# A perceiver block's second cross-attention, taken from pairs of token tiles to single tiles, with operands split across halves of TensorE's array

## The diff under test

A pass now handles one token tile. The steps of tile t+1's projections, and the last steps of tile t-1, are placed between the score matmuls of tile t, and the loops over passes are written out. A step i handles one batch row, both of its head groups g. The key weights are stored without zeros: the two heads of a pair sit in rows 0 to 63 and 64 to 127 and write to two banks. The upper 64 of the 192 context dimensions are kept twice, on partitions 0 to 63 and 64 to 127, one copy for each head group. VectorE adds the mask (now broadcast to all partitions) while it takes the maximum and writes masked scores to SBUF; ScalarE's exponential reads those. The context sums come out transposed (context dimensions on partitions), so the transposes of sums are gone; the last key is subtracted from all other keys' values on VectorE ahead of them and is added back as a bias when the sums leave PSUM. The 64-wide part of the sums keeps its two key chunks apart in the two halves of the partitions; the value projection adds them, with its lower weights stored twice. The last tile's closing projections are placed inside the first part of the scan.

```diff
-        c_wq, c_wk, c_wv, c_wo, c_bo = w3(2, INNER), w3(H1, DC), w3(2, INNER), w3(4, D), w3(D)
+        c_wq, c_wk, c_wv, c_wo, c_bo = w3(2, INNER), w3(4, DC), w3(2, INNER), w3(4, D), w3(D)
...
+        def load_keys3(sp, t):
+            j = t % 2
+            sp.dma_start(cT1[j], I["ctx_T"][t, 0:P, :, :]).then_inc(keys_in[j], 16)
+            for g in range(2):
+                sp.dma_start(cT2[j][g * DC2:(g + 1) * DC2], I["ctx_T"][t, P:DC, :, :]).then_inc(keys_in[j], 16)
+        def load_mask3(sp, t):
+            sp.dma_start(view(mk3[t % 2], "p a b -> p (a b)"),
+                         mask_dram.rearrange("(t b) k -> t (b k)", b=BT)[t:t + 1, :].partition_broadcast(P)).then_inc(keys_in[t % 2], 16)
+        def load_values3(sp, t):
+            j = t % 2
+            sp.dma_start(cN[j].rearrange("p b c d -> p (b c) d")[:, :, 0:DC], I["ctx_N"][t]).then_inc(values_in[j], 16)
             sp.dma_start(view(cLb[j], "p a b -> p (a b)"),
-                         I["ctx_last"].rearrange("(t b) d -> t (b d)", b=BT)[bass.ds(t, 1), :].partition_broadcast(P)).then_inc(ctx_in[j], 16)
...
+            for t in range(2, NT):
+                sp.wait_ge(*PS3.after("sc3", t - 2))
+                sp.wait_ge(*VM3.after("m3_1", t - 2))
+                load_keys3(sp, t)
+                load_mask3(sp, t)
+                sp.wait_ge(*PV3.after("ov3", t - 2))
+                sp.wait_ge(*VK3.after("sub3", t - 2))
+                load_values3(sp, t)
 
...
+            def attn1_queries_keys(t):
+                act.wait_ge(*PP3.after("qk_lo", t))
+                for e in range(2):
+                    nc.scalar.mul(view(qlo3[t % 2], "p b (c e s) -> p e c b s", e=2, s=S)[:, e],
+                                  view(bank[6 + e], "p (c b s) -> p c b s", c=4, s=S), -HD1 ** -0.5).then_inc(AP3.done(f"lo_evac{e}"), 1)
+            def attn1_exp(t, i):
+                for g in range(2):
+                    u = 2 * (i % 2) + g
+                    act.wait_ge(*VM3.after(f"m{i}_{g}", t))
+                    nc.scalar.activation(pr3[u], pr3[u], ACT.Exp, bias=nmx3[:, u:u + 1], scale=-1.0,
+                                         accum_out=sm3[:, u:u + 1]).then_inc(AE3.done(f"e{i}_{g}"), 1)
...
+            def attn1_sums_scalar(t, i):
+                act.wait_ge(*PV3.after(f"ov{i}", t))
+                nc.scalar.activation(oT3[t % 2][:, 0, :, i * S:(i + 1) * S], view(bank[4][:, 0:PW], "p (h s) -> p h s", s=S),
+                                     ACT.Identity, bias=cl3[t % 2][:, i:i + 1]).then_inc(AV3.done(f"oT{i}"), 1)
...
+            def attn1_queries_keys(t):
+                dve.wait_ge(*PP3.after("qk_hi", t))
+                for e in range(2):
+                    nc.vector.tensor_scalar_mul(view(qhi3[t % 2], "p b (c e s) -> p e c b s", e=2, s=S)[:, e],
+                                                view(bank[6 + e][:, 0:PW], "p (c b s) -> p c b s", c=2, s=S),
+                                                -HD1 ** -0.5).then_inc(VP3.done(f"hi_evac{e}"), 1)
...
+            def attn1_max(t, i):
+                dve.wait_ge(*PS3.after(f"sc{i}", t))
+                if i >= 2:
+                    dve.wait_ge(*PR3.after(f"pt{i - 2}", t))
+                elif t:
+                    dve.wait_ge(*PR3.after(f"pt{i + 2}", t - 1))
+                for g in range(2):
+                    u = 2 * (i % 2) + g
+                    nc.vector.tensor_tensor_reduce(pr3[u], bank[g][:, 0:KEYS], mk3[t % 2][:, i, :], 1.0, -MASKED, ALU.add, ALU.min,
+                                                   accum_out=nmx3[:, u:u + 1]).then_inc(VM3.done(f"m{i}_{g}"), 1)
...
+            def attn1_less_last(t, i):
+                j = t % 2
+                if i == 0:
+                    dve.wait_ge(values_in[j], VALUES3 * (t // 2 + 1))
+                nc.vector.tensor_tensor(cN[j][:, i, :, 0:DC], cN[j][:, i, :, 0:DC], cLb[j][:, i, :].unsqueeze(1).broadcast_to((P, 2, DC)),
+                                        ALU.subtract).then_inc(VK3.done(f"sub{i}"), 1)
+            def attn1_sums_vector(t, i):
+                dve.wait_ge(*PV3.after(f"ov{i}", t))
+                dve.wait_ge(*VK3.after("half", t))
+                nc.vector.tensor_scalar_add(oT3[t % 2][:, 1, :, i * S:(i + 1) * S],
+                                            view(bank[5][:, 0:PW], "p (h s) -> p h s", s=S),
+                                            clh3[t % 2][:, i:i + 1]).then_inc(VV3.done(f"oT{i}"), 1)
...
+            def attn1_vector(t):
+                last = t == NT - 1
+                if t:
+                    attn1_probs(t - 1, 3)
+                attn1_last_key(t)
+                attn1_max(t, 0)
+                attn1_less_last(t, 0)
+                if t:
+                    attn1_sums_vector(t - 1, 2)
+                if last:
+                    scan_stats(0)
+                attn1_probs(t, 0)
+                attn1_max(t, 1)
+                attn1_less_last(t, 1)
+                if t:
...
+            def attn1_queries(t):
+                pe.wait_ge(*AP3.after("xnT", t))
+                if t > 2:
+                    pe.wait_ge(*VO3.after("bias", t - 3))
+                for o in range(4):
+                    for k in range(2):
+                        last = mm(bank[7][:, o * P:(o + 1) * P], c_wq[:, k, o * P:(o + 1) * P], xnT3[:, k, :], k == 0, k == 1)
+                last.then_inc(PP3.done("q"), 1)
+            def attn1_queries_keys(t, hi):
+                pe.wait_ge(*(AP3.after("lo_evac1", t) if hi else AP3.after("q_evac", t)))
                 for c in range(4):
+                    for e in range(2):
+                        w, q = c_wk[e * HD1:(e + 1) * HD1, c, :], q3[e * HD1:(e + 1) * HD1, c, :]
+                        if hi:
+                            last = mm(bank[6 + e][c // 2 * DC2:(c // 2 + 1) * DC2, c % 2 * P:(c % 2 + 1) * P], w[:, P:DC], q)
+                        else:
+                            last = mm(bank[6 + e][:, c * P:(c + 1) * P], w[:, 0:P], q)
+                last.then_inc(PP3.done("qk_hi" if hi else "qk_lo"), 1)
+            def attn1_scores(t, i):
+                j = t % 2
+                if i == 0:
+                    pe.wait_ge(*AP3.after("lo_evac1", t))
+                    pe.wait_ge(*VP3.after("hi_evac1", t))
+                    pe.wait_ge(keys_in[j], KEYS3 * (t // 2 + 1))
+                    pe.wait_ge(*VM3.after("m3_1", t - 1))
+                else:
+                    pe.wait_ge(*VM3.after(f"m{i - 1}_1", t))
+                for g in range(2):
+                    mm(bank[g][:, 0:KEYS], qlo3[j][:, i, g * P:(g + 1) * P], cT1[j][:, i, :], True, False)
+                for g in range(2):
+                    last = mm(bank[g][:, 0:KEYS], qhi3[j][g * DC2:(g + 1) * DC2, i, :], cT2[j][g * DC2:(g + 1) * DC2, i, :], False, True)
+                last.then_inc(PS3.done(f"sc{i}"), 1)
+            def attn1_probs_T(t, i):
+                pe.wait_ge(*VR3.after(f"n{i}_1", t))
+                if i >= 2:
+                    pe.wait_ge(*AR3.after(f"pT{i - 2}", t))
+                else:
+                    pe.wait_ge(*AR3.after(f"pT{i + 2}", t - 1))
+                for g in range(2):
+                    for c in range(2):
+                        last = nc.tensor.transpose(bank[2 + i % 2][:, c * PW + g * P:c * PW + (g + 1) * P],
+                                                   pr3[2 * (i % 2) + g][:, c * P:(c + 1) * P], ident)
+                last.then_inc(PR3.done(f"pt{i}"), 1)
+            def attn1_sums(t, i):
+                j = t % 2
+                pe.wait_ge(*AR3.after(f"pT{i}", t))
+                pe.wait_ge(*VK3.after(f"sub{i}", t))
+                for st in (AV3, VV3):
+                    pe.wait_ge(*(st.after(f"oT{i - 1}", t) if i else st.after("oT3", t - 1)))
+                for c in range(2):
+                    mm(bank[4][:, 0:PW], cN[j][:, i, c, 0:P], pT3[i % 2][:, c, :], c == 0, c == 1)
+                for c in range(2):
+                    last = mm(bank[5][c * DC2:(c + 1) * DC2, 0:PW], cN[j][:, i, c, P:DC], pT3[i % 2][:, c, :])
+                last.then_inc(PV3.done(f"ov{i}"), 1)
+            def attn1_values(t):
+                pe.wait_ge(*AV3.after("oT3", t))
+                pe.wait_ge(*VV3.after("oT3", t))
+                if t + 2 < NT:
+                    pe.wait_ge(*VP3.after("hi_evac0", t + 2))
+                for c in range(4):
+                    for k in range(2):
                         for e in range(2):
                             h = 2 * c + e
+                            last = mm(bank[6][e * HD1:(e + 1) * HD1, c * P:(c + 1) * P], c_wv[:, k, h * HD1:(h + 1) * HD1],
+                                      oT3[t % 2][:, k, h, :], k == 0, k == 1)
+                last.then_inc(PO3.done("o"), 1)
+            def attn1_out(t):
+                pe.wait_ge(*AO3.after("o_evac", t))
+                pe.wait_ge(*(VP3.after("hi_evac1", t + 2) if t + 2 < NT else VO3.after("bias", t - 1)))
+                for c in range(4):
```

(225 more changed lines are left out.)

267 lines of the change are left out of this document (69 added, 198 removed).

## The program it belongs to

```python
# x: (32, 32, 256), ctx_768: (32, 257, 192), mask: (32, 257)
def _L1_xattn_ref(x, context, mask, W_q, W_k, W_v, W_o, b_o):
    ...
    scale = DIM_HEAD ** (-0.5)
    q = (x @ W_q).reshape(b, n, HEADS, DIM_HEAD)
    k = (context @ W_k).reshape(b, j, HEADS, DIM_HEAD)
    v = (context @ W_v).reshape(b, j, HEADS, DIM_HEAD)
    sim = jnp.einsum('bihd,bjhd->bhij', q, k) * scale
    max_neg = -jnp.finfo(sim.dtype).max
    sim = jnp.where(mask[:, None, None, :], sim, max_neg)
    attn = jax.nn.softmax(sim, axis=-1)
    out = jnp.einsum('bhij,bjhd->bihd', attn, v).reshape(b, n, INNER)
    return out @ W_o + b_o
...
    x = x + _L1_xattn_ref(_layernorm(x, axis=-1), ctx_768, mask_BxS2_bk0, L1_xattn_W_q, L1_xattn_W_k, L1_xattn_W_v, L1_xattn_W_o, L1_xattn_b_o)
    x = x + _L1_attn_ref(_layernorm(x, axis=-1), L1_attn_ln_w, L1_attn_ln_b, L1_attn_in_proj_w, ...)
    x = x + _L1_ffn_ref(_layernorm(x, axis=-1), L1_ffn_w_gate, L1_ffn_w_up, L1_ffn_w_down)
```

## Where the time went without the edit

| | before |
|---|---|
| median of three runs | 702.89 us |
| the profiled execution | 706.87 us |
| its span | 705.2 us |
| TensorE matmul busy | 625.9 us (89%) |
| TensorE weight load busy | 454.3 us (64%) |
| VectorE busy | 336.6 us (48%) |
| ScalarE busy | 224.4 us (32%) |
| TensorE's share of the chain that ended last | 75% |
| mean granted TensorE clock | 0.949 |
| first and last row maximum of this cross-attention | 328.1 and 530.7 us |

### Its profile

The page is one execution under the profiler, slowest core; times in us unless marked ns, Lnnn a source line. Parts: engine busy times, 40 slices in busy tenths (PEclk is TensorE's granted clock), DMA queues, the critical chain, the costliest instruction groups (busy, mean ns, idle before and its releaser), DMA issues.

```text
span 705.2 us, 11578 instructions
## 1 busy us (share of the span) xinstructions
PE 625.9 (89%) x3864; PEld 454.3 (64%) x3864; DVE 336.6 (48%) x912; ACT 224.4 (32%) x511; POOL 55.1 (8%) x72
## 2 busy tenths in 40 slices
PE   3587878789989999969999999999999978979998
PEld 2354545446488998845865865785686454568886
DVE  2347566553231211234843862782594779452221
ACT  1162716353211111013433433432332655431111
POOL 1001010100400100230000000020010100100000
PEclk9899989987999999979999999999999988989999
DMA  9936089960229887044250061034000000000000
GB/s 258 305 78 164 27 249 383 292 154 1 74 79 354 283 305 282 31 153 141 62 164 0 0 164 60 0 112 112 1 0 1 1 0 2 1 3 0 17 15 31
DMA packets 54016, 76.87 MB, mean 109 GB/s; under 512 B 5429, under 2 KB 42646, under 8 KB 53982
## 3 DMA queue, kind: packets, MB, share of 16 engines
q1 hardware_dynamic: 52446, 72.23, 33.1%
q0 software_dynamic: 1536, 4.20, 1.7%
HBM read 68.26 MB, written 8.16 MB: 108 GB/s over the span
## 4 chain that ended last, share of the span: by engine, by line
PE 75%; DVE 7%; issue 7%; ACT 7%; POOL 2%; DMA 1%; POOLq 0%; DVEq 0%; SPq 0%; ACTq 0%
PE ps L1514 68%; PE ps L1819 2%; PE ps L1527 2%; PE ps L1836 2%; POOL big L640 1%; ACT L759 1%; DVE big L450 1%; ACT big L744 1%; PE ps L1918 1%; ACT big L874 1%; DVE big L1302 1%; DVE big L1368 1%; PE ps L1714 1%; ACT L717 1%; DVE big L1324 1%
## 5 line engine op out<-in xcount | busy, mean ns | idle before, releaser
L1514 PE MATMUL ps<-big 128*128 128x256 f32 (+12 forms) x3400 | 578.3, 356 | 30.9 <-ACT big L705 3.7
L1514 PEld LDWEIGHTS ps<-big 128*128 128x128 f32 (+6 forms) x3400 | 398.9, 178 | 176.2 <-issue 95.8
L835 ACT ACTIVATE big<-ps,big 128x257 f32<-128x257 f32 x64 | 30.5, 477 | 73.6 <-DVE big L1307 43.7
L1527 PE MATMUL ps<-big 128*128 128x128 f32 x80 | 16.6, 352 | 30.8 <-DVE big L450 23.0
L1201 DVE TENSOR_TENSOR big<-big,ps 128x512 f32<-128x512 f32 x16 | 11.0, 689 | 67.4 <-ACT big L801 67.4
L459 POOL TENSOR_TENSOR big<-big 128x2 f32<-128x2 f32 x20 | 14.3, 718 | 321.1 <-DVE big L443 318.1
L1302 DVE TENSOR_REDUCE big<-ps 128x1 f32<-128x257 f32 x64 | 27.1, 424 | 20.7 <-PE ps L1514 20.7
L1527 PEld LDWEIGHTS ps<-big 128*128 128x128 f32 x80 | 11.4, 172 | 37.1 <-DVE big L450 19.1
L699 ACT COPY big<-ps 128x512 f32<-128x512 f32 x20 | 11.7, 586 | 67.7 <-PE ps L1527 67.6
L1282 DVE TENSOR_SCALAR big<-ps 64x256 f32<-64x256 f32 x32 | 13.3, 417 | 38.8 <-ACT big L828 38.8
L1316 DVE SCALAR_TENSOR_TENSOR big<-big,ps 128x192 f32<-128x192 f32 x64 | 26.5, 415 | 4.5 <-PE ps L1514 3.8
(11 more groups left out here) (169 smaller groups left out, 453.2 us busy)
## 6 DMA issues: line engine op xcount, KB each, us to landing
big<-in_e_gu SPq DMA_DIRECT2D x16, 1024.0 KB, 6.5
big<-in_ctx_N SPq DMA_DIRECT2D x16, 768.0 KB
big<-in_ctx_T SPq DMA_DIRECT2D x16, 514.0 KB
big<-in_e_dn SPq DMA_DIRECT2D x16, 512.0 KB, 7.8
big<-in_ctx_T SPq DMA_DIRECT2D x16, 257.0 KB
big<-in_ctx_last SPq DMA_DIRECT2D x8, 384.0 KB
expert_in<-big SPq DMA_DIRECT2D x1, 2944.0 KB, 19.4
big<-expert_in SPq DMA_DIRECT2D x16, 128.0 KB, 6.2
```

Of the source, the lines that this page charges most:

```text
L835: nc.scalar.activation(pr3[s % 4], bank[s % 2][:, 0:KEYS], ACT.Exp, bias=nmx3[:, s % 4:s % 4 + 1], accum_out=sm3[:, s % 4:s % 4 + 1]).then ...
L1514: return nc.tensor.matmul(o, l, r, start=first, stop=last)
L1527: last = nc.tensor.transpose(bk[:, k * PW + j * P:k * PW + (j + 1) * P], rows[j][:, k * P:(k + 1) * P], ident)
```

## A guess before measuring

The prediction took TensorE to bound the kernel where the change acts. Its terms, 702.9 - 32 (tiles) - 5 (first projections) + 3 (last tile), gave 669; it predicted 668 us, with 652 to 685 holding it 8 times in 10.

## Measured

Change in run time: -5.9%.

The kernel takes 663.87 us (median of four runs, 658.72 to 671.51) against 703.26 beside it: a ratio of 0.9408, 95% interval 0.9344 to 0.9472 (the ratio is that of the mean times of fast runs; the 671.51 us run counts as slow and is not in it).

The account below looks back on a forecast made before the run.

Parts of the forecast that it names:

- TensorE stays the bound, VectorE off the path: In the attention, TensorE bounds the kernel, matmul upon matmul; VectorE has about 15 us of work a tile, off the path.
- What a half-array matmul costs: Key-weight and value projections: half-array matmuls overlap only in part (0.148 us against 0.217 at 256 columns), about 3.0 us each.
- Scores, sums and transposes, 3.5 us a step: An attention step, standing for two units: 0.87 + 0.65 + 0.44 + 1.5, about 3.5 us against 3.92 before.
- 1 us of waits a tile: Each attention tile: 1 us of waits added to 23.7 us of work.
- 5 us at the start: First projection block, 15.54 us, partly waited for the experts' sums; its successor needs only one tile, saving some 5 us.
- 3 us given back by the last tile: The last tile has no successor to fill its gaps and gives back about 3 us.
- Eight times the saving of a tile: Over all attention tiles: 4 us saved a tile, 32 us in all.
- The slow rival: Attention: halves don't overlap at N = 128, score banks stall 4 steps of over 7.2 us; about 710 us; slower: 0.04.

## Review

### Why the prediction was right in its sum and wrong in its parts

The main cause, outright: TensorE bounds this attention before and after. A tile takes 22.0 us instead of 28.7, because TensorE's list for it went from 26.6 to 22.0 us and because the 2.1 us a tile of waits beside that list are gone.

The list: of the 4.6 us, 3.4 are the key-weight products (4.8 to 1.4 us). Two heads now run side by side in the two row halves, where zeros had filled the array, and equal shapes stand together: the shape of the weights had changed 16 times in a pair's products, and the upper ones now add one change a tile, the lower ones none. Put alone into the kernel before, halves and order brought it from 704.0 to 687.2 us; with both heads read from one half, which leaves the odd heads' products out of the result and changes nothing else, it took 700.9 beside 702.9. The other 1.2 us are the difference of small gains and losses in the table's other rows, which no run took apart.

The waits: the next tile's projections stand between this tile's scores. Moved behind the tile, they took the kernel from 663.9 to 704.0 us. The shorter list and the interleaving are both needed, and what each is worth does not add up: without overlap in the key-weight products the new kernel lost 18 us, without the interleaving 40, and its whole gain is 39.

- **TensorE stays the bound, VectorE off the path**: right, but for the last tile. Pieces of matmul work fill a steady tile without a gap, and VectorE is busy for 12.9 of its 22.0 us (15 forecast).
- **What a half-array matmul costs**: the step that failed. I read 0.148 us an instruction from the value projection before (32 instructions in 4.74 us) as partial overlap and put key-weight and value products at about 3.0 us each; they measured 1.4 and 2.0. That projection alternated weights of 128 and 64 rows every four instructions, eight changes at 0.18 us: 16 times 0.213 us (a full instruction of 256 columns) for pairs side by side plus 1.4 are 4.8 us. By that count the overlap had been complete, and the changes of shape hid it. This was worth 2.6 us a tile.
- **Scores, sums and transposes, 3.5 us a step**: measured 3.15 + 0.51 = 3.66. I had left out that a step changes shape four times, 0.7 us at 0.17 to 0.18 each. The gain of this part was 1.0 us a tile and not 1.9.
- **1 us of waits a tile**: none came in four of five steady tiles, but only because of the schedule. With the next tile's projections moved behind the tile, a tile took 26.7 us at full clock and 28.7 on average, as much as before the change, and the kernel 704.0. I had priced that at 3 us a tile and 685 us: right for the waits on evacuations (3.3 us), too low for the slower starts after them and for the clock, which fell to half behind them in most tiles. The shorter list alone gains nothing when one tile a pass meets every wait between blocks eight times instead of four.
- **5 us at the start**: it was 8.7. From the first transpose to the first scores went from 18.3 us (308.62 to 326.92) to 9.6 (307.98 to 317.61). My reason, a wait for the experts' sums, was wrong: TensorE worked through that block without idling. It began at half clock (0.50, the lower of its two levels), after 6 us of idleness, and had twice the columns to stream there. In the kernel before the clock was 0.50 up to 313 us and 1.00 from 316 on; in the kernel after it rose at about 313 us. A window of the kernel before:

```profile
310.50:313.00 2.50, 2.50 (x6) 2.05 (x7) 0.63 (x2) 1.14 (x1) 0.00 (x0) 0.50 0.29 45
```

- **3 us given back by the last tile**: it was 5.6. TensorE stands there four times, for 1.27, 1.67, 1.10 and 1.51 us, until VectorE has normalised the probabilities. VectorE's list has work for the scan in between (scaling a weight, 1.05 us at 467.32; layer-norm statistics, 1.31 at 472.40; normalisation, 1.37 at 477.80), so at this end it is on the path.
- **Eight times the saving of a tile**: wrong as a sum. Eight periods of 28.7 us are 229.6, but from the first scores to the scan's transposes the kernel before took 214.9 us (326.92 to 541.78), since the last pair projects for no successor. The kernel after took 175.5 (317.61 to 493.14). Of 8 x 6.7 = 54 us, 39.3 could be had.
- **The slow rival**: its 4 steps of over 7.2 us are some 28.8 us a tile, what a tile took before, so by its own sum it would end near 703 us and not at 710.

From the first scores to the scan I had forecast 32 - 3 = 29 us less, and 5 less ahead of it; in the two profiled executions it was 39.3 and 8.7, 14 us more in all. That a tile saved 6.7 us where 4 were forecast was in large part cancelled by a stretch 15 us shorter than eight tiles. And the medians lie only 39.4 us apart, where the two profiled executions lie 48.2. That 668 us stood so close to 663.9 measured is luck in both respects.

The Trainium skill, TensorEngine Tiling (Array Packing), Key Properties, says that a change of tiling mode drains TensorE; this trace agrees in so far as each change costs, at 0.17 to 0.18 us.

What stays open: the new kernel rose by 18 us with both heads in one row half and by 22 with the heads of one half listed before those of the other, where their tiles account for 14 and 15. In their profiled runs the clock was still 0.50 at 332 and 328 us, where in that of the kernel after it was 1.00 from 314 us on. From the first transpose of tokens to the third they took 37.2 and 33.7 us against 27.0, 6.7 and 5.5 us more than the changed products explain. Why the clock rose later was not tried. Nor did any run put the interleaving alone into the kernel before.

### What to carry to other kernels

Before padding a short matmul with zeros, place it and its neighbour in different halves of the array and group equal shapes: two heads went from 2.41 to 1.21 us, under a third of that from fewer changes of shape. Do not take the price of overlap from a stretch in which shapes alternate: price the changes apart (0.17 to 0.18 us each here). When a pass is made smaller, place the neighbours' independent work between its dependent steps in the same change: without that, 40 us of shorter matmul work and saved waits came to nothing.

### What the runs showed of the hardware that was not expected

A neighbour need not be adjacent. Call a slot 0.107 us, half of the 0.213 us at which full instructions of 256 columns were loaded at full clock. Where the new kernel lists the heads of one row half before those of the other, the key-weight and value products come in longer runs for each part of the array. The upper key-weight products had 4 instructions for each quarter of the array in turn, and these 16 still loaded in 0.45 us, four slots. The lower ones had 8 and 8 per row half, and the loads lengthened by 1.95 - 1.40 = 0.55 us over alternating heads, five slots; the value projection had 16 and 16 per column half, and its block grew by 1.36 us, thirteen slots. With both heads in one row half instead, the upper products had 8 and 8 per column half and grew by 0.89 us, eight slots. To within one slot all fit this estimate: about four instructions, two fp32 matmuls, can wait for a busy part of the array while those behind them go on. That gives 4 slots, 4 + 8 = 12 instead of 8, 12 + 16 = 28 instead of 16, and 4 + 8 = 12 instead of 4. It is a reading of four numbers and was not tested alone.

The Trainium skill, TensorE: Matmul & The Clock Gate, The mechanism, says that matmuls start and end strictly in program order. The 16 loads in 0.45 us, in which four instructions for one quarter stand ahead of the first for the next, do not fit that together with one slot for each instruction of a quarter, and neither does the block around them, which stayed at 3.77 us; the measurement decides here.
